# Attention's table formed inside the norm, its list lookups inside an earlier aggregation, and three waits of the expert stage in other places

**Profile.** How to read it: one execution, slowest core, us unless ns; L and a number is a source line. 1 busy time by engine, 2 the same in 40 slices (tenths; PEclk the granted TensorE clock), 3 DMA queues, 4 the chain that set the end, 5 groups by cost and what they waited for, 6 DMA issues and landing times. The chain is left out here.

```text
span 4281.6 us, 91927 instructions
## 1 busy us (share of the span) xinstructions
PE 3666.9 (86%) x23892; PEld 2670.3 (62%) x23943; DVE 2210.0 (52%) x5681; ACT 1380.2 (32%) x3079; POOL 696.9 (16%) x1288
## 2 busy tenths in 40 slices
PE   4888867499969999998799887399898998799998
PEld 2444435366649957975578655299796544477776
DVE  6988877888850011115577631701304867533333
ACT  2556641477750021033110322400200154233333
POOL 3211100000000000001366642000002664000000
PEclk9999985678779978998899998699999999899999
DMA  3112230222224403410222223154253000100000
GB/s 111 48 72 81 90 121 0 60 88 88 78 106 172 166 0 137 179 68 15 72 52 50 41 58 106 65 188 158 101 199 112 1 1 1 29 8 15 7 15 30
DMA packets 124643, 319.77 MB, mean 75 GB/s; under 512 B 42658, under 2 KB 74897, under 8 KB 109228
## 3 DMA queue, kind: packets, MB, share of 16 engines
q1 hardware_dynamic: 111332, 302.42, 20.3%
q0 software_dynamic: 9760, 8.89, 1.5%
q10 hardware_dynamic: 3404, 6.53, 0.4%
HBM read 245.52 MB, written 72.43 MB: 74 GB/s over the span
## 5 line engine op out<-in xcount | busy, mean ns | idle before, releaser
L557 PE MATMUL ps<-hot_key,hot_src 128*126 128x512 bf16 (+1 forms) x2208 | 412.4, 312 | 77.3 <-DVE hot_key L522 48.5
L522 DVE TENSOR_SCALAR hot_key<-col_iota,run_keys 128x625 bf16<-128x625 int16 x1104 | 394.3, 379 | 0.0
L557 PEld LDWEIGHTS ps<-hot_key,hot_src 128*126 128x126 bf16 x2208 | 214.7, 137 | 266.8 <-DVE hot_key L522 183.8
L1344 PE MATMUL ps<-gnn_u_thirds,near 125*128 125x256 bf16 x3000 | 336.5, 275 | 13.5 <-issue 13.5
L1344 PEld LDWEIGHTS ps<-gnn_u_thirds,near 125*128 125x128 bf16 x3000 | 330.7, 141 | 16.6 <-issue 14.3
L519 DVE TENSOR_SCALAR hot_src<-col_iota,run_srcs 128x125 bf16<-128x125 int16 x828 | 212.4, 257 | 66.9 <-PE ps L557 27.6
L2502 PE MATMUL ps<-xnT,ew 128*128 (+2 forms) x640 | 190.0, 451 | 66.2 <-ACT ehT L2609 51.1
L866 PE MATMUL ps<-row_hot,slot_hot 128*128 128x512 f16 x1088 | 223.6, 358 | 1.5 <-DVE row_hot L1079 1.0
L3724 DVE SCALAR_TENSOR_TENSOR xres<-ps,shares,xres 125x256 f32 x200 | 96.8, 484 | 240.9 <-PE ps L3689 220.1
L2516 PE MATMUL ps<-ew,ehT 128*125 128x256 f32 x800 | 204.4, 399 | 0.0
L2502 PEld LDWEIGHTS ps<-xnT,ew 128*128 128x128 f32 x640 | 123.9, 199 | 119.4 <-ACT ehT L2609 57.0
(11 more groups left out here) (571 smaller groups left out, 6894.3 us busy)
## 6 DMA issues: line engine op xcount, KB each, us to landing
near<-adjacency SPq DMA_DIRECT2D x80, 1562.5 KB, 6.6
adjacency<-counts SPq DMA_DIRECT2D x125, 312.5 KB, 2.2
own_in<-own_rows SPq DMA_DIRECT2D x34, 512.0 KB, 3.9
expert_rows<-rows_y SPq DMA_DIRECT2D x75, 125.0 KB
rows_room<-expert_rows SPq DMA_DIRECT2D x25, 375.0 KB
pair_in<-high_rows SPq DMA_DIRECT2D x34, 256.0 KB, 4.8
pair_in<-low_rows SPq DMA_DIRECT2D x34, 256.0 KB, 5.4
rows_room<-key_rows SPq DMA_DIRECT2D x8, 1024.0 KB
```

The source lines that it names most:

```text
L522: nc.vector.tensor_scalar(hot_key[:, j, :], col_iota[:], run_keys[:, ds(at, 1), j:j + 1].rearrange("p a j -> p (a j)"), None, ALU.is_equal ...
L557: last = nc.tensor.matmul(sums[:, b:e], hot_src[:, j, :], hot_key[:, j, b:e], start=False, stop=True, skip_group_check=True)
L1344: last = nc.tensor.matmul(ps[:, j, 0:width], lead_tiles[BUF[j]][:, k, :], parts.thirds[:, k, i, :], start=(k == 0 and i == 0), stop=(k == ...
```

**Starting point.**

- median of 3 runs: 4258.44 us
- profiled execution, its own time: 4283.31 us
- span of the profile: 4281.6 us
- busy: PE, DVE, ACT, POOL: 86%, 52%, 32%, 16%
- norm of the expert stage, first to last instruction: 1993.5 to about 2005.9 us
- table block, to the first expert product: 2006.1 to 2052.7 us
- expert block, to the next norm: 2052.7 to 2741.2 us

**Task.**

```python
h = xn @ W_gat                                   # 3125 x 16: 4 heads x 4 experts
a_src, a_dst = (h * att_src).sum(-1), (h * att_dst).sum(-1)
e = leaky_relu(a_src[src] + a_dst[dst])          # 65536 edges and a loop per node
ee = exp(e - segment_max(e, dst)[dst])
agg = segment_sum(h[src] * (ee / segment_sum(ee, dst)[dst]), dst) + b_gat
scores = layernorm(agg, ln_gamma, ln_beta).reshape(M, 4, 4).mean(1)
w = softmax(top_k(scores, 2))
for ei in range(4):
    hh = gelu(xn @ W1[ei] + b1[ei], approximate=False)
    out = out + g[ei] * (hh @ W2[ei] + b2[ei])   # g: the softmax weight where ei was chosen, 0 elsewhere
```

**Modification.** The table is formed in the norm's block: each transposed tile is multiplied with `w_gat` as soon as it is there, nodes on partitions, so the turn back by transposes is gone. It is stored by partition (node `t*125+p` at row `p*25+t`), and `place` turns indices accordingly. The split of the table into thirds moves into the expert block. The first four list lookups and the split of `b2` move to the block of the second aggregation, and their results go through DRAM. The list loads, `b1` and the attention vectors are loaded in the norm's block. TensorE starts the first two rows of a group when the first half of the hidden values is there. The last pair of exponentials moves from piece 4 to row 2 of the last group of expert 2; ScalarE waits for `picks_over` one group later, since the first 5 rows of expert 3 have room in `rows_y`; the gates' root moves from row 0 to row 4 of group 3, the gates' exponential from row 3 there to piece 7 of the last group. GpSimd rests between pairs of the last 25 gathers.

```diff
+known_lists = dram("known_lists", (128, 2, 4, SLOTS), I32)
+known_b2 = dram("known_b2", (3, EXPERTS0 * C), BF16)
...
+            if scores:
+                scores.vector(dve, step)
...
+            BEHIND = 3
+            for t in range(T + BEHIND if scores else 0):
+                if t < T:
                     pe.wait_ge(copied, t + 1)
                     pe.wait_ge(xs_ready, t + 1)
                     for c in range(2):
-                        last = nc.tensor.transpose(ps[:, j, c * P:(c + 1) * P],
-                                                   xs[:, j, c * 128:(c + 1) * 128], ident[0:P, 0:P])
+                        last = nc.tensor.transpose(ps[:, t % TG, c * P:(c + 1) * P],
+                                                   xs[:, t % TG, c * 128:(c + 1) * 128], ident[0:P, 0:P])
                     last.then_inc(transposed, 1)
+                if t == BEHIND:
+                    pe.wait_ge(scores.landed, 48)
+                if t >= BEHIND:
+                    pe.wait_ge(copied, t - BEHIND + (TG + 1))
+                    scores.product(t - BEHIND)
...
+class Lists:
+    def __init__(self, tag, stack):
+        def s(name, shape, dt=F32):
+            return stack.enter_context(nc.sbuf_tensor(f"{tag}_{name}", shape, dt))
+        self.row_f = s("row_f", [128, 1])
+        self.row_i = s("row_i", [128, 1], I32)
+        self.over = s("over", [128, 1])
+        self.block_f = s("block_f", [128, 1])
+        self.listed = s("listed", [128, SLOTS], I32)
+        self.known = s("known", [128, 2, 4, SLOTS], I32)
+        self.src_idx, self.first_i = self.known[:, 0, :, :], self.known[:, 1, :, :]
+        self.rows_ready = sem(f"{tag}_rows")
+        self.list_got = sem(f"{tag}_list")
+    def ask(self, dve, step):
+        over, row_f, block_f = self.over[:], self.row_f[:], self.block_f[:]
+        step(nc.vector.tensor_tensor(over, block_f, blocks2[:], ALU.is_ge))
+        step(nc.vector.tensor_tensor(row_f, start2[:], block_f, ALU.add))
+        step(nc.vector.scalar_tensor_tensor(row_f, over, float(2 * LISTROWS), row_f, ALU.mult, ALU.add))
+        step(nc.vector.tensor_scalar(self.row_i[:], row_f, float(LISTROWS - 1), None, ALU.min))
+        step(nc.vector.tensor_scalar(block_f, block_f, 1.0, None, ALU.add))
+        dve.sem_inc(self.rows_ready, 1)
+    def decode(self, dve, step, n, q):
+        dve.wait_ge(self.list_got, n * 16 + 16)
+        step(nc.vector.tensor_scalar(self.src_idx[:, q, :], self.listed[:], 4095, None, ALU.bitwise_and))
+        step(nc.vector.tensor_scalar(self.first_i[:, q, :], self.listed[:], 13, None, ALU.logical_shift_right))
+    def place(self, step, q, place_f, tile_f):
+        step(nc.vector.tensor_copy(place_f, self.src_idx[:, q, :]))
+        step(nc.vector.tensor_scalar(tile_f, place_f, -(P - 1) / 2, 1.0 / P, ALU.add, ALU.mult))
+        step(nc.vector.tensor_scalar(tile_f, tile_f, ROUND, ROUND, ALU.add, ALU.subtract))
+        step(nc.vector.tensor_scalar(tile_f, tile_f, float(-(P * T - 1)), None, ALU.mult))
+        step(nc.vector.scalar_tensor_tensor(place_f, place_f, float(T), tile_f, ALU.mult, ALU.add))
+        step(nc.vector.tensor_copy(self.src_idx[:, q, :], place_f))
+    def look_up_row(self, pool, n):
+        alone(pool, self.rows_ready, n + 1)
+        pool.indirect_dma_start(out=self.listed[:], out_offset=None, in_=list2,
+                                in_offset=bass.IndirectOffsetOnAxis(ap=self.row_i[:, 0:1], axis=0),
+                                bounds_check=LISTROWS - 1, oob_is_err=False).then_inc(self.list_got, 16)
...
+                step = Steps(dve, dve_step)
+                step(nc.vector.memset(lists.block_f[:], 0.0))
+                lists.ask(dve, step)
+                dve.wait_ge(eb2_landed, 16)
+                step(nc.vector.tensor_copy(eb2_part[:], eb2[:]))
+                step(nc.vector.tensor_scalar(b2_parts[:], eb2_part[:], ident[0:3, 0:1], None, ALU.mult))
+                for part in range(1, 3):
+                    step(nc.vector.tensor_tensor(eb2[:], eb2[:], eb2_part[:], ALU.subtract))
+                    step(nc.vector.tensor_copy(eb2_part[:], eb2[:]))
+                    step(nc.vector.scalar_tensor_tensor(b2_parts[:], eb2_part[:], ident[0:3, part:part + 1],
+                                                        b2_parts[:], ALU.mult, ALU.add))
+                for n in range(4):
+                    lists.decode(dve, step, n, n)
+                    if n < 3:
+                        lists.ask(dve, step)
+                    if n >= 2:
+                        lists.place(step, n, place_f[:], place_tile[:])
+                dve.sem_inc(known_ready, 1)
...
+            @block.gpsimd
+            def _(pool):
+                for n in range(4):
+                    lists.look_up_row(pool, n)
+                pool.wait_ge(known_ready, 1)
+                pool.dma_start(known_lists, lists.known[:]).then_inc(known_kept, 16)
+                pool.dma_start(known_b2, b2_parts[:]).then_inc(known_kept, 16)
+                pool.wait_ge(known_kept, 32)
...
+    class TableScores:
+        def __init__(self, stack):
+            self.w_gat = stack.enter_context(nc.sbuf_tensor("w_gat", [128, 2, 16], F32))
+            self.att = stack.enter_context(nc.sbuf_tensor("att", [P, 2, 16], F32))
+            self.prod = stack.enter_context(nc.sbuf_tensor("gat_prod", [P, T, 16], F32))
+            self.landed = sem("gat_landed")
+            self.product_done = sem("gat_products")
+            self.ready = sem("gat_table")
+            self.stored = sem("gat_table_out")
+        def sync(self, sp):
+            for dst, src in ((self.w_gat[:], weight(a["L0_ffn_W_gat"])),
+                             (self.att[:, 0, :], a["L0_ffn_att_src"].rearrange("h e -> (h e)").partition_broadcast(P)),
+                             (self.att[:, 1, :], a["L0_ffn_att_dst"].rearrange("h e -> (h e)").partition_broadcast(P))):
+                sp.dma_start(dst, src).then_inc(self.landed, 16)
+            with nc.allow_non_contiguous_dma(reason="biases as columns"):
+                sp.dma_start(b1[:], a["L0_ffn_b1"].rearrange("e (c p) -> p e c", p=128)).then_inc(b1_landed, 16)
+            sp.dma_start(lists.known[:], known_lists).then_inc(known_landed, 16)
+            sp.dma_start(b2_parts[:], known_b2).then_inc(known_landed, 16)
             load_expert(sp, 0, first_w1, first_w2)
+            for side, name in enumerate(("L0_ffn_att_src", "L0_ffn_att_dst")):
+                sp.dma_start(att_all[:, side, :], a[name].rearrange("h e -> (h e)").partition_broadcast(128)
+                             ).then_inc(att_landed, 16)
             for i, name in enumerate(("b_gat", "ln_gamma", "ln_beta")):
                 sp.dma_start(gat_affine[:, i, :], rows(f"L0_ffn_{name}", 128)).then_inc(affine_landed, 16)
-            sp.wait_ge(table_ready, 1)
-            sp.dma_start(node_table.rearrange("(t p) n -> p t n", p=P), table[:]).then_inc(table_out, 16)
-            sp.wait_ge(table_out, 16)
-        @block.tensor
-        def _(pe):
-            pe.wait_ge(landed, 48)
-            with pe.Fori(0, G) as g:
-                for half, (first, n) in enumerate(HALVES):
-                    pe.wait_ge(piece_out, g * 2 + (half + 1))
-                    for c in range(2):
-                        last = nc.tensor.matmul(ps[0:16, half, 0:n], w_gat[:, c, :],
-                                                xnT[:, c, ds(g * NG + first, n)], start=(c == 0), stop=(c == 1))
-                    last.then_inc(piece_done, 1)
-                pe.wait_ge(piece_out, g * 2 + 4)
-                for j in range(TG):
-                    alone(pe, turned_out, g * TG + (j + 1))
-                    nc.tensor.transpose(ps[0:P, 2 + j, 0:16], hT[:, j * P:(j + 1) * P],
-                                        ident[0:16, 0:16]).then_inc(turned, 1)
-        @block.scalar
-        def _(act):
-            act.sem_inc(piece_out, 2)
-            with act.Fori(0, G) as g:
-                for half, (first, n) in enumerate(HALVES):
-                    act.wait_ge(piece_done, g * 2 + (half + 1))
-                    nc.scalar.activation(hT[:, first:first + n], ps[0:16, half, 0:n],
-                                         ACT.Copy).then_inc(piece_out, 1)
-        @block.vector
-        def _(dve):
-            step = Steps(dve, dve_step)
-            dve.sem_inc(turned_out, TG)
-            with dve.Fori(0, G) as g:
-                for j in range(TG):
-                    t = g * TG + j
-                    alone(dve, turned, t + 1)
-                    nc.vector.tensor_copy(table[:, ds(t, 1), 0:16].rearrange("p t n -> p (t n)"),
-                                          ps[0:P, 2 + j, 0:16]).then_inc(turned_out, 1)
-            dve.wait_ge(landed, 48)
-            dve.wait_ge(turned_out, T + TG)
+            sp.wait_ge(known_landed, 32)
+            sp.wait_ge(self.ready, 1)
+            sp.dma_start(node_table.rearrange("(p t) n -> p t n", t=T), table[:]).then_inc(self.stored, 16)
```

(170 more changed lines are left out.)

111 lines of the change are left out of this document (22 added, 89 removed).

**Predicted.** TensorE was taken to set the time. Start 25, b2 10, early rows 15, exponentials 13 and rests 13, less 4 for the gates' exponential, sum to 72 us: 4186 us, with 4158 to 4216 us 8 times in 10.

**Effect.** The kernel now needs 1.7% less time.

The changed kernel takes 4190.72 us (median of 4 runs, 4175.88 to 4207.69) against 4263.62 us for the kernel before in the same comparison. The ratio is 0.9827, with a 95% interval of 0.9801 to 0.9852: 73.8 us less by the ratio. The prediction said 4186 us.

What follows compares the result with a forecast made beforehand.

Steps and rivals of the forecast that it cites:

- The start: Between norm and first expert product: products inside the norm, 0.5 us a tile, save 25 us of 47 us.
- The wait for b2: In the experts: TensorE's wait for the parts of b2, 10.2 us, goes.
- Early rows: In the experts: starting rows on half the hidden values saves 0.9 us a group, about 17 groups, 15 us.
- The last exponentials: In the experts: they stand later, which saves up to 12.9 us of ScalarE's wait.
- The rests: Between GpSimd's last 25 gathers: they save half, 13 us, of ScalarE's 27.0 us stop with no named releaser.
- The gates' exponential in front of the last rows: Near the end of the experts: its new place costs about 4 us.
- VectorE and GpSimd run beside it with slack: Where the change acts: TensorE sets the time, held up only where its order makes it wait.
- The way to a slower kernel: Second aggregation: four lookups take over 40 us, TensorE lacks banks, gates give back the rest; 4285 us, slower 0.02.

**Why the time came out as forecast, and what was wrong in the parts.**

**The main cause.** The changed kernel is 73.8 us faster (ratio 0.9827) because TensorE waits less in the expert block, and because the block starts sooner. Take the start from the first instruction of the attention's norm to the first expert product, and the block from there to the next norm. By one profile of each kernel the block fell by 66.6 us, from 688.5 to 621.9, and 54 us of that are waits of TensorE: for ScalarE's hidden values 51.1 before and 15.8 us after, before row products 12.4 us for ScalarE's last piece and 10.2 us for the parts of b2, both gone, and 3.9 us new for the gates. The start fell by 17.9 us, since the table is formed inside the norm.

Two things took these waits away, and they help each other. One is that the chain of gathers and sums runs earlier against TensorE's groups: its first gather stands 1.1 us behind the first expert product, before 30.7 us, and the gathers behind its last sums begin 499.8 us behind that product, before 526.9 us. With the table, the lookups and the b2 parts moved, but rows, waits and rests as before, the kernel gained 38.8 us (27.7 to 49.9). The other is that the groups lose their stops, by the rests, the early rows and the moved ScalarE work. With these in the old structure the kernel gained 15.8 us (3.4 to 27.7): there those gathers begin at 525.0 us, hardly earlier than before, and ScalarE waits 32.4 us for the last sums and picks of VectorE, where it waits 18.0 us before. In the changed kernel it does not wait for them. So neither of the two accounts tried, that the waits in the expert block bring most of it or that the earlier lists bring nearly all, holds by itself.

One by one that is 54.6 us, and 73.8 us in one kernel. The difference of 19 us has an interval of about 20 us either way, worked out from the three intervals, so the times alone do not show that the gains join; what shows it is ScalarE's wait, 32.4 us in the old structure and none in the changed kernel. Part of it may also belong to a change that neither of the two kernels had, the wait for VectorE's picks (behind them the room for expert 3's later rows is free) one group later. With all of ScalarE's moves put back in the changed kernel that wait was 7.9 us.

**The total was right, at 72 us forecast; the parts were not all right.** The start was counted 7.1 us too high and the rests about 10 us too low, and these two misses all but cancel: that the total came so near is in part luck.

- *The start: 25 us forecast, 17.9 us measured.* The mechanism was right: the table block is gone, and the two products a tile replace it. The term was mis-sized. By the forecast's 0.5 us for the products and 0.35 us for the transposes before, a tile would take 0.85 us; it took 1.15 us. The forecast took a product for one of the old turns of 16 columns (0.25 us, one matmul in the trace each, 25 in all). A product is two matmuls in the trace, 100 for 50 products (the changed kernel's groups from 1965 to 2008 us; busy us, mean ns):

```profile
L2036 PE MATMUL ps<-w_gat,xnT 128*125 128x16 f32 x100 | 21.5, 340 | 0.0
```

  So a tile's two products took 0.86 us. And the granted clock was 0.50 through all of it, the lower level of 1.2 GHz, where the transposes before had 0.81 and four of the five groups of turns 1.00. No run here separates the count from the clock. These are the windows of the norm's tiles, the changed kernel first, then the kernel before (length; busy us of PE, PEld, DVE, ACT, POOL; PEclk; DMA share; GB/s):

```profile
1969.90:2000.00 30.10, 29.30 (x150) 29.19 (x150) 9.79 (x26) 9.50 (x25) 0.00 (x0) 0.50 0.22 55
```

```profile
1996.60:2005.20 8.60, 8.19 (x50) 6.65 (x50) 7.90 (x24) 7.21 (x24) 0.00 (x0) 0.81 0.00 0
```

- *The wait for b2: 10.2 us forecast, 11.9 us measured* in the first group (22.6 us from its first product to the second group's, where it was 34.5 us). That is with table, lookups and b2 parts moved and the rest as before. The other 1.7 us fit what lies behind the wait: the first row's eight products took 3.72 us after it, 1.99 us without it.
- *Early rows: 15 us forecast, 12.2 us measured* when they alone were put back in the changed kernel (one run), by 13.2 us of waits in 15 groups of at most 0.9 us. Mechanism right, the number of groups slightly high. But their worth was taken as free of the rest, and this step failed: in the old structure they and ScalarE's moved work bought nothing beyond the rests (15.8 us with all three, 17 us with the rests alone).
- *The last exponentials: up to 12.9 us forecast, 12.4 us measured* more block when all of ScalarE's moves together were put back (one run, whose launch time of 4182.09 us shows no loss against the median of 4190.72). The size agrees, the account doesn't: the waits are 7.3 us for the exponentials and 7.9 us for the picks, which the forecast left out. And with table, lookups and b2 parts moved alone, the exponentials at their old place, the 12.9 us were already gone.
- *The rests: 13 us forecast, as half of a doubtful 27.0 us; measured 22.7 us* of block when they alone are taken out of the changed kernel, and 23.9 us when they alone are put into the old one, where the timed ratio gives 17 us. The doubt was about whether the gathers were the cause; the stop comes and goes with their being unbroken.
- *The gates' exponential in front of the last rows: 4 us forecast, 3.9 us measured* as TensorE's wait. It was not all lost: from TensorE's last product to the next norm it took 38.0 us in the changed kernel and 41.1 us before, and 41.1 us again with ScalarE's moves put back. The forecast had left this end as it was.
- *"VectorE and GpSimd run beside it with slack": wrong as a rule for the block.* ScalarE stands in line between them and TensorE. The old structure with early rows shows it, with 32.4 us of ScalarE waiting for sums.
- *The way to a slower kernel did not come about.* That way was that the four lookups hold up TensorE in the second aggregation. They held VectorE from 1627 to 1661.4 us, but TensorE there has five banks and showed no wait but the 5.5 us at its start, which both kernels have.

**What to carry to other kernels.**

Where one engine does work for two chains in a written order, a faster main chain arrives sooner at the side chain's results. Look at how far the side chain is ahead at each such point before you add up gains; here two sets of changes worth 39 and 16 us one by one made 74 together. And when waits without a releaser stand beside a burst of GpSimd's indirect DMAs, put a small rest between pairs of them first: here three lines were worth some 20 us.

**What the runs showed of the hardware.**

**Unbroken indirect gathers stop another engine.** 25 gathers of GpSimd, one every 1.30 us, come with stops of ScalarE of 3.6, 8.9 and 14.5 us on row evictions, the last two with their products long done; TensorE worked on until it needed the hidden values behind them, and then waited 18.90 us. With a memset and a wait after every second gather there was no such stop (on these rows 1.8 us at most in every kernel with rests), and the last sums landed later by only 8 us (VectorE waited 48 us for them, without rests 40 us). What exactly ScalarE lacks stays open. The Trainium skill, page "Runtime: NRT & Kernel Launch", section "Instruction fetch mechanics", says that a taken branch out of the two pages at hand makes the engine fetch its target by DMA before it can go on. The stops lie in groups of loops that ScalarE had just entered, which would fit, but no run here shows which transfer it waited for.

**TensorE stayed at 1.2 GHz while it was busy.** In the norm with products of 16 columns its records fill 29.30 of 30.10 us at a granted clock of 0.50, and the other four kernels with this norm have the same 29.30 us of records and the same 0.50 there. The clock rose in the first expert group, 0.93 from 2008.5 to 2030 us. The Trainium skill, page "TensorE: Matmul & The Clock Gate", Part 1, says that the throttled state is the default and that activity releases it; the second half of that is not what this stretch shows, by its 29.30 us of records.

**The code ahead of the stage has more than one speed.** The norm began between 1964.2 and 1994.5 us in the eight profiles, among them 1964.8, 1993.5 and 1993.8 us for kernels with the same code up to there. From 1500 to 1638 us the granted clock was 0.77 in the kernel before and 0.89 in the same kernel with rests. So a single span proves nothing below 30 us here. The start repeats better: it was 41.2 us in all five kernels that form the table in the norm, and 59.2, 59.1 and 62.9 us in the three that do not. How well the block repeats is not shown, since each kernel has one profile.
